# First cross-attention: four heads of 96 rows packed into three blocks of 128, and value and output products one slot later

## The chip, the cores and the metric

One core of one Trainium2 chip runs the whole program in one launch. The metric is the device time of one execution in microseconds (us). Three executions of the kernel before took 3001.57, 2995.85 and 2995.51 us; the median is 2995.85 us.

## The reference, cut to what matters

The program is a transformer of two layers over 32 sequences of 64 latent rows, 512 wide. Each layer is a cross-attention over 128 context rows per sequence, a self-attention and a feed-forward part. Only the first cross-attention is touched:

```
H, KV, HD = (16, 4, 96); G = H // KV          # four query heads share one key/value head
hidden = concatenate([context, latents], axis=1)   # 128 + 64 = 192 keys
q = (latents @ Wq.T).reshape(b, q_len, H, HD)
k = (hidden @ Wk.T).reshape(b, s_len, KV, HD)
v = (hidden @ Wv.T).reshape(b, s_len, KV, HD)
scores = einsum('bkgqd,bksd->bkgqs', q, k) / sqrt(HD)
attn = softmax(scores)
out = einsum('bkgqs,bksd->bkgqd', attn, v)
return out.reshape(b, q_len, H * HD) @ Wo.T
x = x + _L0_xattn_ref(_layernorm(x), ctx_4096, Wq, Wk, Wv, Wo)
```

## The kernel before, in words

Five stages run one after another on the same engines: first cross-attention (`X0`), self-attention (`A0`), feed-forward (`F0`), second cross-attention (`X1`, heads of 128), self-attention (`A1`), and then a closing feed-forward part. The latent rows `X` stay on the chip. Nearly every float32 operand is split into a high and a low bf16 part (`HI`, `LO`); a product is three matmuls (`PASSES`, line 1491): high by high, high by low, low by high.

`X0` runs over four key/value heads h, and within each over eight groups g of four sequences; heads 1 and 2 are one loop, heads 0 and 3 are written out. A group has six projections ("fills"), each into one of two PSUM banks in turn:

- q0 and q1: the queries of two heads each, 4 x 3 matmuls of 256 columns for each head with 96 stationary columns (24 matmuls a fill);
- kl and kc: keys of the latent rows (12 matmuls of 256 columns) and of the context (12 of 512);
- vc and vl: values of the context (48 matmuls of 96 columns) and of the latent rows (24 of 96).

ScalarE copies a fill out of PSUM as the high part (line 1056; vl in four pieces at line 1053), VectorE subtracts to get the low part (lines 1256, 1258, 1251), and only then is the bank free for the fill after next.

For each of the four sequences u of a group: TensorE computes the scores (6 matmuls of 192 columns); VectorE takes the maximum (line 1262); ScalarE the two exponentials with their sums (line 1064); VectorE the reciprocal (1266); GpSimd the normalisation (942); ScalarE the high copy (1073, step "top"); GpSimd two low parts (948, 949); SyncE issues a DMA that turns these probabilities (836); TensorE multiplies with the values ("pv", line 1567: five matmuls of 256 columns, that is four heads of 64 rows, into 96 PSUM partitions); ScalarE (1077) and VectorE (1271) split the product into `att`. For each two sequences TensorE makes the output product ("out": four heads, each three matmuls of 512 columns over 96 rows), and VectorE adds it to `X` (1276). The context is brought in by DMA (816), copied high by ScalarE (1041) and low by GpSimd (937), step "ctx". The layer-normed latent rows of a group come by DMA (827).

The order is written by hand as a list of slots, one for each (g, u), in `cross_slot`; every engine plays the same list in order and skips steps in which it has no part. A slot holds for TensorE, in this order: pv of sequence u; one early fill; the scores of sequence u + 3; at times a late fill; at times an out. Early and late fills by slot: slot 0 kc of the next group; slot 1 vc, then vl, of the next group; slot 2 q0, and slot 3 q1, then kl, of the group after next. "out" stands at the end of slot 2 (sequences 0 and 1) and of the next group's slot 0 (sequences 2 and 3). ScalarE has in a slot: pv copy, early fill copy, ctx copy, top, late fill copy, exponentials; VectorE: pv low, early fill low, maximum, late fill low, addition to `X`, reciprocal.

The waits that the prediction speaks of: kc waits for all four ctx low parts of its group, the last of which stands in slot 3. pv waits for its turned probabilities, for its bank to be free of the pv before, and SyncE does not turn the probabilities of u before pv of u - 2 has read the same buffer (semaphore `pv_full`). The head's Wo is split (lines 367 and 381) at the end of slot 1 of group 0, after the last out of the head before, and the first out of the head waits for it. In the last head the row steps of the next layer norm and the loading and splitting of the next stage's weights stand between these steps; in the first head the layer norm of rows 6 to 15.

Of the kernel before, what the change touches and what calls it, by code (L numbers as in the profile page):

```python
# [26 lines left out]
GB = 4  # L27
# [11 lines left out]
class Cross:  # L39


    def __init__(self, name, heads, hd):
# [4 lines left out]
        self.scale = float(hd) ** -0.5  # L47
        self.fills = [("q", n) for n in range(self.nh // 2)] + [("kc", 0), ("kl", 0), ("vc", 0), ("vl", 0)]
# [6 lines left out]
        else:  # L55
            self.chunks = [("wq", 0, KC), ("wk", 0, KC), ("wv", 0, KC), ("wo", 0, self.nh)]
# [71 lines left out]
def build(nc, a, out, layers=6):  # L128
    ctx = ExitStack()
    with ctx:  # L130
# [71 lines left out]
        for c, early, low, mid, late in ((X0, 0, None, None, None), (X1, 12392, 28776, 55872, 59968)):  # L202
# [4 lines left out]
            if c is X0:  # L207
                w.wq = [cv([m], BF16), cv([m], BF16)]
                w.wk, w.wv = cv([2, KC * c.hd], BF16), cv([2, KC * c.hd], BF16, 20992)
                w.wo = cv([2, c.nh * D], BF16)  # L210
# [4 lines left out]
                w.att = cv([GT, 2, c.nh * P], BF16)  # L215
# [18 lines left out]
        class SelfBufs:  # L234
# [59 lines left out]
                 "t_free pv_full pv_hi pv_free o_full o_free bias_in shifted summed top_ok plo_ok wo_in bq_in bk_in pt_go xg_go lo_go bias_lo bz_ok "  # L294
# [15 lines left out]
        once = ("ln_stat ln_mv ln_rstd ln_xn xr_hi xr_lo f1_ok wo_in bq_in bk_in pt_go xg_go lo_go bias_lo bz_ok ident_set ident_ok const_ok x_out bias_in wt_in gb_in wsum wsum_ps wm wt_ok nmr_ok ms_ok rms_ok z_ok am_ok sc_ok "  # L310
# [30 lines left out]
        def wchunk(c, part, name, i, n):  # L341
# [7 lines left out]
            d = w.wo[0:hd, part, :].rearrange("p (h m) -> p h m", h=c.nh)  # L349
            return d[:, i:i + n, :], hd, D  # L350
# [8 lines left out]
        def w_split_hi(act, c, n, h):  # L359
# [6 lines left out]
            d, stage = chunk_dst(c, HI, n)  # L366
            act.activation(d, stage, ACT.Copy).then_inc(sm["w_hi"], 1)  # L367

        def w_split_lo(dve, c, n, h):
# [11 lines left out]
            dve.tensor_tensor(lo, stage, hi, ALU.subtract).then_inc(sm["w_free"], 1)  # L381
# [37 lines left out]

        def latent_io(c, ps, par, part, b, j):  # L420

            return (ps[64 * b:64 * b + 64, 0:GT * c.hd].rearrange("p (t m) -> p t m", m=c.hd),
                    vl_view(c, par, part)[64 * j:64 * j + 64, :, b, :])

        def cross_slot(c, g, u, last):
# [3 lines left out]
            def put(what, n, ahead=0):  # L429
                if what in ("scores", "exp", "norm", "top"):  # L430
                    ahead, n = divmod(n, GB)
                if not (last and g + ahead >= NG):
                    order.append((what, n, g + ahead))
            if g < NG or not last:
# [3 lines left out]
                put("pv", u)  # L438
# [8 lines left out]
            if u == 0 and g > 0:  # L447
                put("out", 1, -1)
            if u == 2:
# [5 lines left out]
            if (g, u) == (0, 1):  # L455
# [3 lines left out]
        def cross_head(c, h, last):  # L459

            slots = []
            for g in range(NG):
                for at, u in ((g, 1), (g, 2), (g, 3), (g + 1, 0)):
                    slots.append([(c, what, n, h * NG + G, G % 2, h + G // NG, G % NG) for what, n, G in cross_slot(c, at, u, last)])
# [50 lines left out]
        def opening():  # L515
# [8 lines left out]
            slots = [first] + cross_rest(X0) + cross_head(X0, 0, False)  # L524
# [1299 lines left out]
```

## Time and profile before

| | |
|---|---|
| median of 3 runs | 2995.85 us |
| profiled execution | 3002.26 us |
| its span, first to last instruction | 3000.4 us |
| mean granted TensorE clock | 0.944 of 2.4 GHz |
| TensorE matmuls busy | 2649.3 us, 88% |
| VectorE, ScalarE, GpSimd busy | 54%, 50%, 51% |
| `X0` on the time axis | about 66 to 820 us |

Busy time of TensorE (PE) is a union of records, each of which reaches into the next, as matmuls are pipelined; how long a batch of matmuls takes is read from its start to the start of the next batch. PEld is the loading of stationary operands, which runs beside the matmuls. "Idle before" names what ended the idle time ahead of an instruction.

### The profile page before, as it was taken

How to read it: one execution, taken by the hardware profiler on the slowest of the kernel's cores; microseconds unless marked ns; L12 is line 12 of the kernel's file. 1: busy time of each engine (PE TensorE's matmuls, PEld its weight loads, DVE VectorE, ACT ScalarE, POOL GpSimd, SP SyncE). 2: the span in 40 equal slices, each digit the busy share in tenths (PEclk: the TensorE clock that was granted, in tenths of full speed). 3: DMA queues.
4: the chain of work that ended last, by engine and by line, in shares of the span. 5: the costliest groups of instructions: out<-in, count | busy, mean ns of one | idle time of the engine just before them, and what ended most of it. 6: DMA issues, size and time to landing. Idle time of an engine off the chain costs nothing.

```text
span 3000.4 us, 67983 instructions
## 1 busy us (share of the span) xinstructions
PE 2649.3 (88%) x26904; PEld 1901.3 (63%) x27058; DVE 1614.2 (54%) x2880; ACT 1486.9 (50%) x3654; POOL 1537.5 (51%) x1468
## 2 busy tenths in 40 slices
PE   4999999988888879998999999999999999957765
PEld 3777777777655556665776677676776676534442
DVE  3554444445678875664334433434334444568887
ACT  3665565555444442334555555545555555434346
POOL 3665555556555555555444444444444555545553
PEclk9999999999999999999999999999999999978777
DMA  6665544557545652333343434343434345433332
GB/s 199 146 146 111 128 116 116 122 129 149 137 84 116 128 114 81 92 96 76 86 116 84 109 83 116 89 109 82 116 85 112 76 113 127 94 71 89 63 67 71
DMA packets 628811, 318.26 MB, mean 106 GB/s; under 512 B 537348, under 2 KB 545412, under 8 KB 628488
## 3 DMA queue, kind: packets, MB, share of 16 engines
q1 hardware_dynamic: 628488, 313.82, 45.3%
q8 instruction: 220, 3.60, 0.5%
q14 instruction: 103, 0.84, 0.1%
HBM read 158.54 MB, written 25.17 MB: 61 GB/s over the span
## 4 chain that ended last, share of the span: by engine, by line
PE 63%; DVE 17%; ACT 6%; issue 5%; POOL 4%; DMA 3%; SPq 1%; ACTq 0%; DVEq 0%
PE bank L1491 57%; PE bank L1567 6%; DMA arena<-arena 2%; DVE arena L1343 2%; DVE arena L1338 2%; DVE arena L1348 2%; POOL arena L937 2%; DVE arena L381 1%; DVE arena L1321 1%; ACT arena L367 1%; DVE arena L1331 1%; ACT arena L1129 1%; ACT arena L1041 1%; ACT arena L1125 1%; ACT arena L1064 1%
## 5 line engine op out<-in xcount | busy, mean ns | idle before, releaser
L1491 PE MATMUL bank<-arena 128*128 128x512 bf16 (+6 forms) x9271 | 1276.0, 294 | 52.5 <-DVE arena L381 30.7
L1491 PEld LDWEIGHTS bank<-arena 128*128 128x128 bf16 (+2 forms) x9408 | 758.1, 100 | 514.3 <-issue 70.5
L1491 PE MATMUL bank<-xg,arena 128*128 128x256 bf16 (+1 forms) x7584 | 922.5, 280 | 70.2 <-DMA xg<-xn_scratch 35.9
L1491 PEld LDWEIGHTS bank<-xg,arena 128*128 128x128 bf16 (+1 forms) x7584 | 782.3, 107 | 171.1 <-issue 57.5
L942 POOL TENSOR_TENSOR arena<-arena 128x384 f32<-128x384 f32 (+1 forms) x256 | 308.3, 1204 | 513.2 <-DVE arena L1266 513.1
L937 POOL TENSOR_TENSOR arena<-arena 128x512 bf16<-128x512 f32 x256 | 305.6, 1195 | 423.3 <-ACT arena L1041 423.3
L1056 ACT ACTIVATE arena<-bank 128x512 bf16<-128x512 f32 (+3 forms) x384 | 211.5, 551 | 544.2 <-PE bank L1491 543.6
L1258 DVE TENSOR_TENSOR arena<-bank,arena 128x512 bf16<-128x512 f32 (+2 forms) x256 | 171.8, 672 | 395.2 <-ACT arena L1056 395.0
L1064 ACT ACTIVATE arena<-bank,arena 128x192 f32<-128x192 f32 x768 | 312.6, 419 | 77.8 <-DVE arena L1262 75.8
L1567 PE MATMUL bank<-arena 128*96 128x256 bf16 (+1 forms) x1280 | 254.5, 330 | 41.8 <-DMA arena<-arena 32.6
L1276 DVE TENSOR_TENSOR X<-bank,X 128x512 f32<-128x512 f32 x128 | 88.4, 691 | 341.9 <-PE bank L1491 341.9
L1077 ACT ACTIVATE arena<-bank 96x256 bf16<-96x256 f32 (+1 forms) x256 | 125.2, 489 | 281.7 <-PE bank L1567 281.6
L949 POOL TENSOR_TENSOR arena<-arena 128x256 bf16<-128x256 f32 (+1 forms) x256 | 233.8, 913 | 0.0
L973 POOL TENSOR_TENSOR arena<-arena 128x1024 f32<-128x1024 f32 x64 | 127.7, 1995 | 166.3 <-DVE arena L1350 166.3
L1567 PEld LDWEIGHTS bank<-arena 128*96 128x96 bf16 (+1 forms) x1280 | 131.8, 111 | 125.3 <-DMA arena<-arena 37.5
L1262 DVE TENSOR_REDUCE arena<-bank 128x2 f32<-128x384 f32 (+1 forms) x256 | 190.9, 746 | 0.1
L1271 DVE TENSOR_TENSOR arena<-bank,arena 96x256 bf16<-96x256 f32 (+1 forms) x256 | 141.7, 553 | 79.9 <-ACT arena L1077 73.3
L1073 ACT ACTIVATE arena<-arena 128x384 bf16<-128x384 f32 (+1 forms) x256 | 172.7, 675 | 15.2 <-POOL arena L942 15.2
L977 POOL TENSOR_TENSOR arena<-arena 128x1024 bf16<-128x1024 f32 x64 | 137.2, 2144 | 60.3 <-ACT arena L1135 60.3
L1041 ACT ACTIVATE arena<-arena 128x512 bf16<-128x512 f32 x256 | 158.2, 621 | 0.2 <-DMA arena<-in_ctxT 0.2
L1491 PE MATMUL bank<-arena,xg 128*128 128x128 bf16 (+3 forms) x2097 | 151.3, 227 | 6.7 <-DVE arena L1372 4.3
L1064 ACT ACTIVATION_READ_ACCUMULATOR arena<-bank,arena 128x1 f32 x768 | 156.6, 204 | 0.0
(132 smaller groups left out, 2593.8 us busy)
## 6 DMA issues: line engine op xcount, KB each, us to landing
arena<-in_ctxT SPq DMA_DIRECT2D x256, 256.0 KB, 3.5
xg<-xn_scratch SPq DMA_DIRECT2D x176, 256.0 KB, 3.5
xn_scratch<-arena SPq DMA_DIRECT2D x80, 256.0 KB, 3.0
wstage<-in_L_xattn_Wq SPq DMA_DIRECT2D x8, 1024.0 KB
wstage<-in_L_xattn_Wo SPq DMA_DIRECT2D x8, 1024.0 KB
arena<-arena SPq DMA_TRANSPOSE x320, 3.7
X<-in_x SPq DMA_DIRECT2D x4, 1024.0 KB, 10.7
out_x<-X SPq DMA_DIRECT2D x16, 256.0 KB, 2.0
```

What stands on the lines that cost most here:

```text
L937: pool.tensor_tensor(xb[c].cT[:, par, LO, n, :], xb[c].cstage[:, par, n, :], xb[c].cT[:, par, HI, n, :], ALU.subtract).then_inc(sm["ctx_ok ...
L942: pool.tensor_tensor(probs[:, n % 2], probs[:, n % 2], rinv[:, n % 2, 0:c.pairs].unsqueeze(2).to_broadcast([P, c.pairs, KEYS]), ALU.mult). ...
L949: pool.tensor_tensor(both[:, :, KEYS + L:2 * KEYS], p32[:, :, 0:S], both[:, :, 0:S], ALU.subtract).then_inc(sm["plo_ok"], 1)
L1041: act.activation(xb[c].cT[:, par, HI, n, :], xb[c].cstage[:, par, n, :], ACT.Copy).then_inc(sm["ctx_hi"], 1)
L1056: e = act.activation(dst, src, ACT.Copy, scale=c.scale if kind in ("kc", "kl") else 1.0)
L1064: e = act.activation(xb[c].probs[:, n % 2, j, :], score_view(c, n)[:, j // 2, j % 2, :], ACT.Exp, bias=negmax[:, n % 2, j:j + 1], scale=1. ...
L1073: act.activation(xb[c].xpb[:, n % 2, :, 0:KEYS], xb[c].probs[:, n % 2], ACT.Copy).then_inc(sm["top_ok"], 1)
L1258: e = dve.tensor_tensor(lo, src, hi, ALU.subtract)
L1262: dve.tensor_reduce(negmax[:, n % 2, 0:c.pairs].rearrange("p (s j) -> p s j", j=2), score_view(c, n), AX.X, ALU.max, negate=True).then_inc ...
L1271: dve.tensor_tensor(at[LO], pv_ps[0:c.hd, 0:c.nh * L].rearrange("p (h t) -> p h t", h=c.nh), at[HI], ALU.subtract).then_inc(sm["pv_free"], 1)
L1491: mm = pe.matmul(ps, stat(s), mov(m), start=first and n == 0, stop=last and n == 2, skip_group_check=True)
L1567: mm = pe.matmul(pv_ps[0:hd, 0:m], stat, turned[:, :, chunk, :], start=i == 0, stop=i == 4, skip_group_check=True)
```

## The change

For `X0` alone (`packed`), the four heads of 96 become three blocks of 128. Block i holds the 96 columns of head i and 32 of the columns of the fourth head.

- Wq is split into this order by two ScalarE and two VectorE operations in place of one each; Wo is loaded into it by two DMAs in place of one.
- q0 is blocks 0 and 1, q1 is block 2 alone, each with 128 stationary columns. The copy out of PSUM becomes three ScalarE and three VectorE operations for q0 and two and two for q1: the 32 rows of the fourth head are moved to their place beside the other heads'. The scores are as before.
- pv becomes 45 matmuls, each with 32 stationary columns, into four groups of 32 PSUM partitions: in five sets three matmuls of 128 columns and two of 64, in five more sets three and one of 64. The result stands as three blocks of 128 rows by 64 columns.
- out takes three blocks of 128 rows in place of four heads of 96: 9 matmuls for 12.
- pv of sequence u, and out, with all their copies, stand one slot later (`lag`): pv of u - 1 in slot u, out at the end of slots 3 and 1, the Wo split at the end of slot 2 of group 0, the next stage's row steps one slot later; the stage gets one more slot at its end. Scores, fills, ctx and top keep their places.

```
+        self.packed = hd == 96
+        self.lag = 1 if self.packed else 0
+        self.outs = 3 if self.packed else self.nh
...
+        def packings(c, part, n):
+            d, stage = chunk_dst(c, part, n)
+            if isinstance(c, Cross) and c.packed and c.chunks[n][0] == "wq":
+                d = d.rearrange("p k (i m) -> p k i m", i=3)
+                own = stage[:, :, 0:3 * c.hd].rearrange("p k (i m) -> p k i m", i=3)
+                fourth = stage[:, :, 3 * c.hd:4 * c.hd].rearrange("p k (i m) -> p k i m", i=3)
+                return [(d[:, :, :, 0:c.hd], own), (d[:, :, :, c.hd:P], fourth)]
+            return [(d, stage)]
...
+            if isinstance(c, Cross) and c.packed and c.chunks[n][0] == "wo":
+                act.wait_ge(sm["wo4_in"], 16 * (h + 1))
+            for d, stage in packings(c, HI, n):
+                e = act.activation(d, stage, ACT.Copy)
+            e.then_inc(sm["w_hi"], 1)
...
+        def packed_io(c, m, par, part):
+            n = 1 if m else 2
+            ps = proj_ps[m % 2][:, 0:n * GB * L].rearrange("p (h b t) -> p h b t", h=n, b=GB)
+            q = q_view(c, par, part)
+            io = [(ps[0:c.hd], q[:, :, 2 * m:2 * m + n, :].rearrange("p b h t -> p h b t"))]
+            for j in range(n):
+                i = 2 * m + j
+                io.append((ps[c.hd:P, j], q[32 * i:32 * i + 32, :, 3, :]))
+            return io
...
-                put("pv", u)
+                put("pv", u - c.lag)
...
-            if u == 0 and g > 0:
+            elif u == 0:
+                put("pv", -c.lag)
+            if u == c.lag:
                 put("out", 1, -1)
-            if u == 2:
+            if u == 2 + c.lag:
                 put("out", 0)
...
-            if (g, u) == (0, 1):
+            if (g, u) == (0, 1 + c.lag):
                 order += [("w", n, 0) for n in c.out_w]
...
+            if last and c.lag:
+                G = h * NG + NG - 1
+                slots.append([(c, "out", 1, G, G % 2, h, NG - 1)])
...
-            return [(where + 4 * g + (1 if n == 0 else 3), g * GT + n, s) for g in range(NG) for n in range(GT)]
+            return [(where + 4 * g + (1 if n == 0 else 3) + c.lag, g * GT + n, s) for g in range(NG) for n in range(GT)]
...
+                    sp.dma_start(stage[0:c.hd], heads[0:3 * c.hd].rearrange("(i p) m -> p i m", i=3)).then_inc(w_in[n % 2], 16)
+                    sp.dma_start(stage[c.hd:P], heads[3 * c.hd:4 * c.hd].rearrange("(i p) m -> p i m", i=3)).then_inc(sm["wo4_in"], 16)
...
+                        elif kind == "q" and c.packed:
+                            for src, dst in packed_io(c, m, par, HI):
+                                e = act.activation(dst, src, ACT.Copy)
...
+                first, third, fourth = (0, slice(0, 2 * L)), (1, slice(0, L)), (1, slice(L, 2 * L))
+                moved = [(slice(v * L, (v + 1) * L), fourth, 3, v, i) for v in range(3) for i in range(5)]
+                packed_pv = []
+                for i in range(5):
+                    packed_pv += [(slice(0, 2 * L), first, r, r, i) for r in range(3)] + moved[2 * i:2 * i + 2]
+                for i in range(5):
+                    packed_pv += [(slice(2 * L, 3 * L), third, r, r, i) for r in range(3)] + moved[10 + i:11 + i]
...
+                        if kind == "q" and c.packed:
+                            for j in range(1 if m else 2):
+                                i = 2 * m + j
+                                for k in range(KC):
+                                    mm = product(ps[:, j * GB * L:(j + 1) * GB * L], lambda s: w(wq, s, k, i * P, (i + 1) * P),
+                                                 lambda s: xg[:, par, :, s, k, :], k == 0, k == KC - 1)
...
+                        if c.packed:
+                            for cols, mov, r, v, i in packed_pv:
+                                stat, chunk = terms[i]
+                                mm = pe.matmul(pv_ps[32 * r:32 * r + 32, cols], stat[:, 32 * v:32 * v + 32], turned[:, mov[0], chunk, mov[1]],
+                                               start=i == 0, stop=i == 4, skip_group_check=True)
+                            mm.then_inc(sm["pv_full"], 1)
+                            return
...
-                        for q_ in range(c.nh):
-                            mm = product(out_ps[:, :], lambda s: att[0:hd, n, s, q_ * P:(q_ + 1) * P],
-                                         lambda s: wo[0:hd, s, q_ * D:(q_ + 1) * D], q_ == 0, q_ == c.nh - 1)
+                        for q_ in range(c.outs):
+                            mm = product(out_ps[:, :], lambda s: att[:, n, s, q_ * P:(q_ + 1) * P],
+                                         lambda s: wo[:, s, q_ * D:(q_ + 1) * D], q_ == 0, q_ == c.outs - 1)
```

## Rows read from the trace of the kernel before

**Rows 1.** Busy times on the page: busy us (share of the span) and instructions

```profile
PE 2649.3 (88%) x26904; PEld 1901.3 (63%) x27058; DVE 1614.2 (54%) x2880; ACT 1486.9 (50%) x3654; POOL 1537.5 (51%) x1468
```

**Rows 2.** Busy times by stretch; columns PE, PEld, DVE, ACT, POOL, clock, DMA share, GB/s

```profile
632.00:800.00 168.00, 151.29 (x1346) 118.06 (x1346) 98.95 (x214) 93.40 (x254) 102.95 (x128) 0.94 0.60 136
72.00:800.00 728.00, 689.02 (x6560) 548.41 (x6558) 368.07 (x822) 419.46 (x1187) 416.13 (x537) 0.98 0.56 127
```

**Rows 3.** TensorE's matmuls, timeline: start us, record us, what (times)

```profile
386.83 5.88 PE L1491 MATMUL bank<-arena 128*96 128x512 bf16 x30
...
399.82 3.25 PE L1491 MATMUL bank<-arena 96*128 96x192 bf16 x18
402.91 0.71 PE L1567 MATMUL bank<-arena 128*96 128x256 bf16 x5
403.46 2.78 PE L1491 MATMUL bank<-xg,arena 128*96 128x256 bf16 x24
406.08 0.66 PE L1491 MATMUL bank<-arena 96*128 96x192 bf16 x6
406.58 1.48 PE L1491 MATMUL bank<-xg,arena 128*96 128x256 bf16 x12
...
408.67 5.88 PE L1491 MATMUL bank<-arena 128*96 128x512 bf16 x30
414.39 0.71 PE L1567 MATMUL bank<-arena 128*96 128x256 bf16 x5
414.93 2.70 PE L1491 MATMUL bank<-arena 128*128 128x96 bf16 x54
```

**Rows 4.** Waits of TensorE from 72 to 800 us: total, times, longest

```profile
PE bank L1567 <- DMA arena<-arena: 16.6, 14, 5.0
PE bank L1491 <- DVE arena L381: 8.7, 4, 2.8
PE bank L1567 <- DVE arena L1271: 5.6, 5, 1.9
PE bank L1491 <- POOL arena L937: 2.7, 13, 0.7
```

**Rows 5.** The self-attention's matmuls of 32 stationary columns, timeline of TensorE

```profile
994.78 0.27 PE L1613 MATMUL bank<-row,arena 128*128 128x256 bf16 x1
994.98 0.56 PE L1661 MATMUL bank<-arena 128*32 128x64 bf16 x48
...
1018.54 0.56 PE L1661 MATMUL bank<-arena 128*32 128x64 bf16 x48
1019.03 0.72 PE L1491 MATMUL bank<-xg,arena 128*128 128x256 bf16 x5
```

**Rows 6.** The copies behind slot 3's q1, timeline of ScalarE, VectorE and GpSimd

```profile
406.28 0.59 ACT L1056 ACTIVATE arena<-bank 96x512 bf16<-96x512 f32 x1 [2.24 <-PE bank L1491]
406.77 0.62 ACT L1041 ACTIVATE arena<-arena 128x512 bf16<-128x512 f32 x1
406.90 0.69 DVE L1258 TENSOR_TENSOR arena<-bank,arena 96x512 bf16<-96x512 f32 x1 [2.24 <-ACT arena L1056]
407.47 1.15 POOL L937 TENSOR_TENSOR arena<-arena 128x512 bf16<-128x512 f32 x1 [2.45 <-ACT arena L1041]
```

**Rows 7.** ScalarE and VectorE, groups by shape, 72 to 800 us: busy us, mean ns

```profile
L1064 ACT ACTIVATE arena<-bank,arena 128x192 f32<-128x192 f32 x248 | 101.5, 414 | 41.1 <-DVE arena L1262 40.3
L1053 ACT ACTIVATE arena<-bank 64x192 bf16<-64x192 f32 x124 | 40.2, 324 | 4.7 <-PE bank L1491 1.0
L1262 DVE TENSOR_REDUCE arena<-bank 128x2 f32<-128x384 f32 x124 | 67.5, 544 | 0.0
L1251 DVE TENSOR_TENSOR arena<-bank,arena 64x192 bf16<-64x192 f32 x124 | 44.1, 355 | 41.3 <-ACT arena L1053 40.0
```

**Rows 8.** A late transpose in the last head, timeline of SyncE

```profile
646.26 0.57 SPq L780 DMA_DIRECT2D wstage<-in_L_attn_Wq  x1
...
650.28 1.42 SPq L836 DMA_TRANSPOSE arena<-arena  x1
```

**Rows 9.** The same, timeline of TensorE

```profile
658.92 1.30 PE L1567 MATMUL bank<-arena 128*96 128x256 bf16 x5 [4.99 <-DMA arena<-arena]
```

**Rows 10.** The Wo split at the second loop head, timelines of ScalarE, VectorE

```profile
446.78 1.90 ACT L367 ACTIVATE arena<-wstage 96x2048 bf16<-96x2048 f32 x1
448.71 2.29 DVE L381 TENSOR_TENSOR arena<-wstage,arena 96x2048 bf16<-96x2048 f32 x1 [1.07 <-ACT arena L367]
```

More of the change, by code:

```diff
@@ L55, in __init__ @@
         else:
-            self.chunks = [("wq", 0, KC), ("wk", 0, KC), ("wv", 0, KC), ("wo", 0, self.nh)]
+            self.chunks = [("wq", 0, KC), ("wk", 0, KC), ("wv", 0, KC), ("wo", 0, self.outs)]
         self.nw = len(self.chunks)
@@ L348, in wchunk @@
                 return d[:, i:i + n, :], P, hd
-            d = w.wo[0:hd, part, :].rearrange("p (h m) -> p h m", h=c.nh)
-            return d[:, i:i + n, :], hd, D
+            rows = P if c.packed else hd
+            d = w.wo[0:rows, part, :].rearrange("p (h m) -> p h m", h=c.outs)
+            return d[:, i:i + n, :], rows, D
+        def packings(c, part, n):
[6 more added lines that the diff above has]
+            return [(d, stage)]
         def chunk_dst(c, part, n):
@@ L380, in w_split_lo @@
                 return
[L381 removed]
+            for (hi, stage), (lo, _) in zip(packings(c, HI, n), packings(c, LO, n)):
+                e = dve.tensor_tensor(lo, stage, hi, ALU.subtract)
+            e.then_inc(sm["w_free"], 1)
         def stage_of(slot, rows, n, m):
@@ L423, in latent_io, with cross_slot @@
                     vl_view(c, par, part)[64 * j:64 * j + 64, :, b, :])
-        def cross_slot(c, g, u, last):
+        def cross_slot(c, g, u, last, first=False):
             order = []
             def put(what, n, ahead=0):
-                if what in ("scores", "exp", "norm", "top"):
+                if what in ("scores", "exp", "norm", "top", "pv"):
                     ahead, n = divmod(n, GB)
-                if not (last and g + ahead >= NG):
+                if not (last and g + ahead >= NG or first and g + ahead < 0):
                     order.append((what, n, g + ahead))
@@ L463, in cross_head @@
                 for at, u in ((g, 1), (g, 2), (g, 3), (g + 1, 0)):
-                    slots.append([(c, what, n, h * NG + G, G % 2, h + G // NG, G % NG) for what, n, G in cross_slot(c, at, u, last)])
+                    slots.append([(c, what, n, h * NG + G, G % 2, h + G // NG, G % NG) for what, n, G in cross_slot(c, at, u, last, first)])
+            if last and c.lag:
+                G = h * NG + NG - 1
+                slots.append([(c, "out", 1, G, G % 2, h, NG - 1)])
             return slots
@@ L1251, in step @@
                                 e = dve.tensor_tensor(latent_io(c, proj_ps[n % 2], par, LO, b, j)[1], src, hi, ALU.subtract)
+                        elif c.fills[n][0] == "q" and c.packed:
+                            for (src, hi), (_, lo) in zip(packed_io(c, c.fills[n][1], par, HI), packed_io(c, c.fills[n][1], par, LO)):
+                                e = dve.tensor_tensor(lo, src, hi, ALU.subtract)
                         else:
```

31 lines of the change are left out of this document (16 added, 15 removed).

## The prediction

> **What bounds the kernel now.** I read the page's busy times first [rows 1]: TensorE is busy 88% of the span, no other engine over 54%. As that is a mean over unlike stages, the busy times by stretch come next [rows 2]. In the first cross-attention, 72 to 800 us, TensorE is busy 689.0 of 728 us (95%) at a granted clock of 0.98 of 2.4 GHz; ScalarE has 58%, GpSimd 57%, VectorE 51%. Then the timeline of TensorE [rows 3], read from start to start: one group of four slots, from the kc at 386.83 to the kc at 408.67, takes 21.84 us, and its matmuls follow each other with next to no gap. So here a matmul less is time less, until another engine's chain ends later. The waits [rows 4] say what else is there: 16.6 us in 14 waits of pv for turned probabilities, 8.7 us in four waits for a Wo split, 5.6 us for VectorE's low part of the pv before, 2.7 us of kc for GpSimd's last context part.
>
> **Part by part.** The stage has 32 groups, 64 outs and 128 pvs.
>
> *q.* 24 matmuls take 2.62 us (403.46 to 406.08) [rows 3], 0.109 us each. The rows show 96 stationary columns; with 128 the same 256 columns stream. A 128-wide matmul of 256 columns has a record of 0.27 us [rows 5]; of the batch here the last one's is 2.78 - 23 x 0.109 = 0.27 us too, so I price them alike. q1 loses 12: 1.31 us a group, 32 times: **-41.9 us**.
>
> *out.* The 18 matmuls at 399.82 last until 402.91, 3.09 us; six of them are scores, which take 0.50 us (406.08 to 406.58); so twelve of 512 columns take 2.59 us [rows 3]. A quarter less is 0.65 us, 64 times: **-41.4 us**. Both are full prices only while TensorE is the bound, which it is in the rows named.
>
> *pv.* Now five matmuls, 0.55 us (402.91 to 403.46) [rows 3]. The new 45 have no row of their own; the nearest is the self-attention's product, 48 matmuls of 32 stationary and 64 moving columns, in twelve sets of four that run side by side: 0.49 us from 1018.54 to the next work at 1019.03 [rows 5], 0.041 us a set, leaving that mode included. Entering it costs too: the 256-column matmul at 994.78 is followed after 0.20 us, not 0.109 [rows 5], so 0.09 us. The five new sets with one 64-column moving part cost 5 x 0.041 = 0.20 us. In the other five, three matmuls stream 128 columns; 64 more columns are a quarter of the step from 256 to 512 columns (0.216 - 0.109 = 0.107), 0.027 us, so 5 x 0.068 = 0.34 us. With the entry 0.63 us, 0.08 more than now: **+10 us**. The ends: below, 45 at the pace of the 48, 0.46 us, is -12 us; above, all 45 one after another (15 of 0.055, 30 of 0.027 us) is 1.64 us, +140 us. I take the value nearest to the row.
>
> *The later slot.* What turns u's probabilities still needs the same copies, and is now also held until pv of u - 2, 0.63 us into the slot after; but pv reads it a slot later, 3.7 to 6 us. The 16.6 us of waits [rows 4] are mostly under 2 us, and the longest, 5.0 us, is a transpose issued at 650.28 behind a weight load of 1 MB from 646.26 and read at 658.92 [rows 8, 9]. A slot covers nearly all of it. I take 12 us, and 2 more for the clock, whose mean is 0.94 in the last head against 0.98 over the stage [rows 2]: **-14 us** (ends: 0 and -22). What stands behind that wait on SyncE (context loads three groups ahead, row loads two ahead, weights, row steps) moves with it by under a slot and is read later than that. The outs and VectorE's additions to X move with the pvs; nothing of the next stage reads them within a slot.
>
> *The copies of q.* q0 takes three ScalarE and three VectorE operations for one and one, q1 two and two for one. For those of 32 rows the nearest are vl's pieces, 0.32 and 0.36 us [rows 7]; I take 0.35 and 0.38. That adds about 1.0 us to each engine a group, against 19.7 us: their shares stay under 70%. But a chain gets longer than its cover. Counted from the start of slot 2: pv 0.63, q0 2.62, 0.20 until the copy starts (406.08 to 406.28) [rows 3, 6], ScalarE 0.49 + 2 x 0.35 to 4.64, VectorE 0.65 + 2 x 0.38 to 6.05, maximum 0.54 and exponentials 2 x 0.41 with their sums [rows 7] to 7.5; then in ScalarE's order pv copy, q1 copies to 8.6, ctx 0.62 to 9.2, and GpSimd's part 1.15 us [rows 6] to 10.4. TensorE, without waits, reaches kc at 3.75 (slot 2) + 5.69 (slot 3: 0.63 + 1.31 + 0.50 + 1.31 + 1.94) + 0.63 = 10.07. So kc waits some 0.35 us where it now waits 2.7 us in 13 times: **+6 us** (ends -3, if TensorE is late, and +48, if the chain is 1.5 us longer). The chain is caught up within kc's own 2.6 us.
>
> *The Wo split.* It waits for the last out of the head before, now in slot 1, and the first out in slot 3 waits for it; 1.90 + 2.29 us now [rows 10], three quarters of that with 1536 columns for 2048. Slot 2 is shorter than slot 1 or 2 were, so 0.7 us more each of four times: **+3 us** (-4 to +8). The pv copy, q1 copy and ctx copy behind it on ScalarE wait as long, under the out.
>
> *First and last head.* VectorE has layer norms and, in the last, splits of 2.29 us [rows 10] between its steps: 99.0 of 168 us [rows 2], and would have about 75% of a shorter time; in-order steps there will hold TensorE more often than the five times of now [rows 4]. **+6 us** (0 to +16). The slot added at the end: **+1 us** (0 to +3), as the next stage's fills stand in those slots.
>
> The sum: -41.9 - 41.4 + 10 - 14 + 6 + 3 + 6 + 1 = -71.3 us. The profiled execution took 3002.3 us, 1.9 around its span of 3000.4, so 2931; it is 6.4 us above the median of the three runs, 2995.85, and against that the time is **2925 us**.
>
> **The rivals.**
>
> A. *The copies become the bound.* If ScalarE's and VectorE's chain behind q0 is 1 us longer than I count (three PSUM reads in strided rows, a later context part), each of 32 groups waits 1 us more: 2925 + 32 = 2957 us. For it: that chain ends within 0.4 us of TensorE already. Against: TensorE waits under 3 us in all for ctx today [rows 4]. The Trainium skill, "TensorEngine Tiling (Array Packing)", PSUM Bottleneck, says the same in general: tiling speeds up the matmuls but not the copies out of PSUM, which may become the bottleneck.
>
> B. *Everything beside the matmuls is hidden.* pv at its lower end (-12 for +10), no price for copies, splits and heads (-15): 2925 - 22 - 15 = 2888, and halfway 2906 us. For it: the shares of the other engines.
>
> C. *The 45 small matmuls do not run side by side.* Then pv costs 1.64 us and the time is 2925 - 10 + 140 = 3055 us, slower than before. The rest of the sum is -81 us, 0.63 us a pv, so this decides from a pv of 1.18 us on. Against it: 48 such matmuls in 0.49 us [rows 5], 0.010 us each, where one of them alone streams for 0.027; what differs is that two of 64 columns follow each other in one group of partitions while three of 128 run. A milder form stands in the Trainium skill, "TensorE: Matmul & The Clock Gate", Wait — 56ns, not 53.3ns?: a matmul never starts sooner than about 25 ns after the one before, however small. By that figure (an estimate) a pv would take 1.13 us, and the time would be 2925 - 10 + 74 = 2989 us. The trace does not agree: 0.010 us from start to start [rows 5].
>
> **How the numbers follow.** Forecast, 2908 to 2944 us: 0.59. B, below 2908: 0.15. A, 2944 to 2975: 0.18. C: 0.02 at 2989 and 0.03 at 3055, and 0.03 for a stall that I do not see, from 2975 to above the time before. The range 2898 to 2960 leaves out part of B, A's far end and C. This kernel's measurement tells a change from none at about 0.2%, 6 us. Faster: 0.59 + 0.15 + 0.18, 0.02 for 2989 (just over the 6 us) and 0.01 of the unseen stall, 0.95; same: 0.01 of that stall; slower: 0.03 of C and 0.01 of that stall, 0.04.
>
> **What would show it.** In the profile after: q 36 matmuls a group and out 9, start to start 3.93 and 1.94 us; a pv of 45 matmuls 0.5 to 0.7 us from its first to the next work; waits of TensorE for turned probabilities under 5 us; kc's wait for GpSimd a few tenths in most groups; a group of 19.5 to 20 us; the later stages unchanged. Wrong if a group stays above 20.8 us, if pv takes over 1 us, or if waits for ScalarE's or VectorE's copies appear in every slot.

## The result, and the profile after

The changed kernel took **2965.8 us** (median of four runs, 2960.97 to 2968.21) against 2996.6 us for the kernel before on the same chip: a ratio of 0.9891 [0.9877, 0.9905]. The forecast was 2925 us, its range 2898 to 2960. The direction was right; of the 71 us forecast, 31 came. The profiled execution of after took 2968.2 us (span 2966.3), 2.4 us above its median.

The page of after, busy times, to be read against [rows 1]:

```profile
PE 2597.7 (88%) x31602; PEld 1815.5 (61%) x31602; DVE 1641.1 (55%) x2980; ACT 1513.6 (51%) x3754; POOL 1540.9 (52%) x1468
```

TensorE's busy time is 51.6 us less, but the span fell by only 34.1: TensorE stands still for 17.5 us more. VectorE and ScalarE each have 27 us more work. The busy times of the stage (after, columns as in [rows 2]):

```profile
632.00:800.00 168.00, 139.02 (x2327) 99.86 (x2326) 106.50 (x232) 95.18 (x252) 101.68 (x117) 0.93 0.65 140
72.00:800.00 728.00, 658.93 (x11419) 487.83 (x11408) 414.42 (x956) 457.98 (x1308) 430.77 (x549) 0.96 0.63 136
```

In these 728 us TensorE is now busy 659 us, not 689, and the mean granted clock fell from 0.98 to 0.96. The stage's last kc stands at 732 us, before at 775, so the window holds 43 us more of what follows it, and the busy times of VectorE and ScalarE in it cannot be set against [rows 2]. From the stage's first to its last kc TensorE is busy 626.4 of 689.0 us, before 686.7 of 735.1. The timeline of TensorE over slots 2 and 3 of one group, counterpart of [rows 3]:

```profile
398.43 0.62 PE L1630 MATMUL bank<-arena 128*32 128x128 bf16 x45
399.24 2.78 PE L1538 MATMUL bank<-xg,arena 128*128 128x256 bf16 x24 [0.19 <-DMA xg<-xn_scratch]
401.85 0.66 PE L1538 MATMUL bank<-arena 96*128 96x192 bf16 x6
402.44 0.62 PE L1630 MATMUL bank<-arena 128*32 128x128 bf16 x45
403.00 1.48 PE L1538 MATMUL bank<-xg,arena 128*128 128x256 bf16 x12
404.32 0.66 PE L1538 MATMUL bank<-arena 96*128 96x192 bf16 x6
405.16 1.51 PE L1538 MATMUL bank<-xg,arena 128*96 128x256 bf16 x12 [0.18 <-DVE arena L1298]
406.50 2.10 PE L1538 MATMUL bank<-arena 128*128 128x512 bf16 x9
408.54 0.62 PE L1630 MATMUL bank<-arena 128*32 128x128 bf16 x45
409.45 2.79 PE L1538 MATMUL bank<-arena 128*96 128x512 bf16 x12 [0.29 <-DVE arena L1303]
```

What the matmuls cost is as forecast: q0 and q1 take 2.61 + 1.32 = 3.93 us from start to start (3.93 forecast), the nine of out 2.04 us to the pv behind them (1.94 forecast, and 0.09 to enter the pv's mode), and the 45 of a pv are followed by the next work after 0.56 us. Before a pv, six scores are followed after 0.59 us, not 0.50, so that entry is 0.09 us, and a pv costs 0.65 us with it (0.63). Now look at the two brackets. After six scores kl would start at 404.82; it starts at 405.16, once VectorE has written q0's low parts. After a pv of 0.56 us kc would start at 409.10; it starts at 409.45. A group in the middle of a head, from kc to kc, takes 20.2 us, where its matmuls alone need some 19.45 and before took 21.8.

The waits of TensorE from 72 to 800 us (total, times, longest), against [rows 4]:

```profile
PE bank L1538 <- DMA xg<-xn_scratch: 17.1, 10, 3.8
PE bank L1538 <- DVE arena L399: 12.9, 4, 3.3
PE bank L1630 <- DVE arena L1318: 12.6, 10, 2.4
PE bank L1538 <- DVE arena L1303: 7.0, 21, 0.4
PE bank L1630 <- DMA arena<-arena: 4.3, 2, 3.3
...
PE bank L1538 <- DVE arena L1298: 3.0, 16, 0.3
```

The waits of pv for turned probabilities fell from 16.6 to 4.3 us, as forecast. In their place stand waits for row loads (17.1 us), which were no row of mine, more for VectorE's low part of the pv before (12.6 us, before 5.6), and small waits for q's and kc's copies in nearly every group (from start to start; the view lists waits over 0.15 us alone). The Wo split (12.9 us, before 8.7) is about as long as forecast. The window leaves out both ends of the stage: from 38 to 835 us the kernel before waits 26.7 us in 16 waits for turned probabilities, after 5.1 in 3.

The copies behind q0, timelines of ScalarE, VectorE and GpSimd in the same group, against [rows 6]:

```profile
402.13 1.37 ACT L1097 ACTIVATE arena<-bank 96x512 bf16<-96x512 f32 x3 [2.68 <-PE bank L1538]
403.54 1.57 DVE L1298 TENSOR_TENSOR arena<-bank,arena 96x512 bf16<-96x512 f32 x3 [3.07 <-ACT arena L1097]
405.13 0.56 DVE L1309 TENSOR_REDUCE arena<-bank 128x2 f32<-128x384 f32 x1
405.73 0.42 ACT L1108 ACTIVATE arena<-bank,arena 128x192 f32<-128x192 f32 x1 [1.16 <-DVE arena L1309]
406.75 0.77 ACT L1097 ACTIVATE arena<-bank 96x256 bf16<-96x256 f32 x2
407.54 0.63 ACT L1082 ACTIVATE arena<-arena 128x512 bf16<-128x512 f32 x1
408.24 1.16 POOL L978 TENSOR_TENSOR arena<-arena 128x512 bf16<-128x512 f32 x1 [0.49 <-ACT arena L1082]
```

Read it as one chain: q0's last matmul ends, three ScalarE copies end at 403.50, three VectorE operations at 405.11 (kl starts 0.05 us later), maximum, exponentials, q1's copies, the context's copy, and GpSimd's part ends at 409.40 (kc starts 0.05 us later). It is 10.97 us after slot 2's start at 398.43; I had counted 10.4. In this group 0.25 us of it is a wait of q0 for its rows (399.24, where a pv of 0.56 us would let it start at 398.99), which delays TensorE as much as the chain.

### The profile page after: what moved, and what is told of

It reads as the page before. It is cut to its first block, busy times and chain, and to the rows that moved or that the text cites. A ratio compares the mean times of both kernels' runs of the same rounds, so it can differ in the third digit from the quotient of the medians.

```text
span 2966.3 us, 77437 instructions
## 1 busy us (share of the span) xinstructions
PE 2597.7 (88%) x31602; PEld 1815.5 (61%) x31602; DVE 1641.1 (55%) x2980; ACT 1513.6 (51%) x3754; POOL 1540.9 (52%) x1468
## 4 chain that ended last, share of the span: by engine, by line
PE 60%; DVE 20%; ACT 7%; issue 6%; DMA 3%; POOL 2%; SPq 1%; ACTq 0%; DVEq 0%
PE bank L1538 54%; PE bank L1635 4%; DVE arena L1390 2%; DVE arena L1385 2%; DVE arena L1395 2%; DMA xg<-xn_scratch 2%; DVE arena L399 2%; DVE arena L1298 2%; ACT arena L1108 1%; ACT arena L1097 1%; DVE arena L1368 1%; ACT arena L383 1%; DVE arena L1378 1%; DVE arena L1309 1%; PE bank L1630 1%
## 5 line engine op out<-in xcount | busy, mean ns | idle before, releaser
L1538 PE MATMUL bank<-arena 128*128 128x512 bf16 (+5 forms) x9216 | 1265.9, 294 | 54.6 <-DVE arena L399 33.3
L1538 PEld LDWEIGHTS bank<-arena 128*128 128x128 bf16 (+2 forms) x9216 | 737.1, 100 | 501.9 <-issue 66.5
L1538 PE MATMUL bank<-xg,arena 128*128 128x256 bf16 (+1 forms) x7200 | 892.1, 283 | 97.6 <-DMA xg<-xn_scratch 50.3
L1538 PEld LDWEIGHTS bank<-xg,arena 128*128 128x128 bf16 (+1 forms) x7200 | 721.6, 103 | 228.0 <-issue 62.2
L1100 ACT ACTIVATE arena<-bank 128x512 bf16<-128x512 f32 (+2 forms) x320 | 173.8, 544 | 398.8 <-PE bank L1538 397.9
L1305 DVE TENSOR_TENSOR arena<-bank,arena 128x512 bf16<-128x512 f32 (+1 forms) x192 | 127.9, 666 | 273.9 <-ACT arena L1100 273.9
L1121 ACT ACTIVATE arena<-bank 128x192 bf16<-128x192 f32 (+1 forms) x256 | 119.2, 466 | 232.5 <-PE bank L1635 216.3
L1318 DVE TENSOR_TENSOR arena<-bank,arena 128x192 bf16<-128x192 f32 (+1 forms) x256 | 133.0, 520 | 65.9 <-ACT arena L1121 62.8
L1635 PE MATMUL bank<-arena 128*128 128x512 bf16 x640 | 161.2, 383 | 7.3 <-DMA arena<-arena 6.4
L1173 ACT ACTIVATE arena<-arena 128x1024 f32<-128x1024 f32 x64 | 67.6, 1056 | 180.6 <-DVE arena L1390 180.6
```

Of the source, the lines that this page charges most:

```text
L1100: e = act.activation(dst, src, ACT.Copy, scale=c.scale if kind in ("kc", "kl") else 1.0)
L1318: dve.tensor_tensor(at[LO], pv_ps[:, 0:c.outs * L].rearrange("p (h t) -> p h t", h=c.outs), at[HI], ALU.subtract).then_inc(sm["pv_free"], 1)
L1538: mm = pe.matmul(ps, stat(s), mov(m), start=first and n == 0, stop=last and n == 2, skip_group_check=True)
L1635: mm = pe.matmul(pv_ps[0:hd, 0:m], stat, turned[:, :, chunk, :], start=i == 0, stop=i == 4, skip_group_check=True)
```

## The experiments

All ratios are against the kernel before on the same chip, with the 95% interval; times are medians of four or five runs.

**The parts alone.** The packing without the later slot (pack_only), and the later slot without the packing (lag_only):

```diff
 # pack_only
-        self.lag = 1 if self.packed else 0
+        self.lag = 0
 # lag_only (and att, wo, pv copies over c.hd rows again)
-        self.packed = hd == 96
-        self.lag = 1 if self.packed else 0
+        self.packed = False
+        self.lag = 1 if hd == 96 else 0
```

> The packing alone: q, out and value product in three blocks, but every step in its old slot (lag 0). Theory S (the later slot only moved the lateness of the DMA queue and of SyncE from the value product to the row loads): TensorE waits about 16 us for turned probabilities as before the change, under 3 us for row loads (17.1 us in 10 waits with the change), and the time is within 8 us of the changed kernel's 2966. Rival P (my forecast: the later slot is worth 14 us): waits for turned probabilities 20 us or more and the time about 2980.

> The later slot alone: value product, out and the Wo split one slot later, heads of 96 unpacked. Theory S: waits for turned probabilities fall from 16.6 us to under 5, waits for row loads or half-clock time come in their place, and the time is within 6 us of the kernel before (2997). Rival P: about 2983, as forecast for that part.

pack_only took 2981.9 us, 0.9941 [0.9918, 0.9964]; lag_only 2961.9 us, 0.9883 [0.9866, 0.9899]. The later slot alone brings 35 us, more than the whole change; the packing alone, for which my sum without the slot has 57, brings 15. pack_only came out as its rival P has it; lag_only is 21 us under the lower of its two expectations, so both missed. TensorE's longest rows of waits, 72 to 732 us, first of pack_only (its longest alone), then of lag_only:

```profile
PE bank L1630 <- DMA arena<-arena: 43.2, 35, 5.3
```

```profile
PE bank L1635 <- DVE arena L1318: 7.6, 5, 2.3
PE bank L1538 <- DVE arena L399: 6.2, 4, 1.6
PE bank L1538 <- DMA xg<-xn_scratch: 5.5, 3, 2.1
```

Shorter matmuls alone make the chain that turns the probabilities late, for more than a quarter of the pvs. With the slot, and long matmuls, every steady group of lag_only is 21.6 us with no wait, and the granted clock of the stage, 0.99, is the highest here, with out_three's below:

```profile
72.00:800.00 728.00, 697.96 (x6809) 561.70 (x6811) 386.73 (x860) 430.22 (x1204) 430.40 (x544) 0.99 0.57 135
```

**The row loads.** Are the 17 us of waits for row loads time that can be had back? rows_early issues them one slot earlier in SyncE's order, from the second head on:

```diff
-                if u == 0:
+                if u == 0 and (first or not c.lag):
                     put("xin", 0, 2)
+                if u == 3 and c.lag and not first:
+                    put("xin", 0, 3)
```

> The changed kernel, but from the second head on the load of a group's latent rows stands one slot earlier in SyncE's order, ahead of the transpose that now waits for the later value product. Theory S-queue (SyncE's own order made the row loads late): waits for row loads fall from 17.1 us to under 7 (those of the first head stay), half-clock time falls with them, and the time is about 2952 to 2958. Rival S-DMA (the DMA queues are late behind the 1 MB weight loads whatever SyncE's order): no change beyond 4 us, 2966.

2962.1 us, 0.9891 [0.9872, 0.991]: no gain that can be told from none. Between the stage's first and last kc the waits for rows fell from 18.9 to 7.3 us, and those for VectorE's low part of pv rose from 5.8 to 16.5. The wait moved: SyncE's order did make the row loads late, but the 2952 to 2958 us expected of that did not come. (The profiled execution, 2951.5 us, was the shortest of four.)

**The copies of q.** few_copies is after without the 32-row copies of the fourth head (ScalarE's and VectorE's), from the third group on; that part of q is then left stale. few_high leaves out ScalarE's alone, few_low VectorE's alone.

```diff
-                            for src, dst in packed_io(c, m, par, HI):
+                            for src, dst in packed_io(c, m, par, HI)[0:1 if late else 3]:
...
```

(VectorE's loop over the low parts is cut short in the same way.)

> The changed kernel without the copies of the fourth head's 32 rows (ScalarE and VectorE) past the first two groups; the fourth head's queries then stay those of the first groups. Theory Q (the extra copies of q hold the banks of kl and kc): the waits of kl and kc for VectorE's low parts, start to start some 0.35 us each a group, go, and the time is 15 to 25 us less, 2941 to 2951. Rival: those waits come from the shorter slots themselves and stay; under 6 us less.

> The changed kernel without ScalarE's copies of the fourth head's 32 rows past the first two groups (VectorE's low parts of them stay and subtract old high parts). Leaving out both engines' pieces took 42 us off the changed kernel (2924). If the two engines' pieces lie one behind the other in the same chain (bank of kl, maximum, exponentials, q1 copies, context part), each is worth about half: 2940 to 2950. If ScalarE's order alone decides: under 2935.

> The changed kernel without VectorE's low parts of the fourth head's 32 rows past the first two groups (ScalarE's high copies stay). One chain: about half of the 42 us, 2940 to 2950. ScalarE alone: 2960 or more.

few_copies took **2924.3 us**, 0.9761 [0.974, 0.9782]: 41.5 us under after, about twice the 15 to 25 us expected. That it is also the forecast's time is chance, as the last part shows. Its TensorE, two slots of a group:

```profile
302.88 0.66 PE L1539 MATMUL bank<-arena 96*128 96x192 bf16 x6
303.47 0.62 PE L1631 MATMUL bank<-arena 128*32 128x128 bf16 x45
304.03 1.49 PE L1539 MATMUL bank<-xg,arena 128*128 128x256 bf16 x12
305.35 0.66 PE L1539 MATMUL bank<-arena 96*128 96x192 bf16 x6
305.84 1.48 PE L1539 MATMUL bank<-xg,arena 128*96 128x256 bf16 x12
...
309.19 0.62 PE L1631 MATMUL bank<-arena 128*32 128x128 bf16 x45
309.75 3.28 PE L1539 MATMUL bank<-arena 128*96 128x512 bf16 x18
```

kl now follows the scores after 0.49 us, not 0.84, and kc the pv after 0.56, not 0.91: the two waits, 0.70 us together, are gone, and a steady group takes 19.4 us. few_high took 2936.9 us, 0.9789 [0.9765, 0.9813], few_low 2944.6 us, 0.9832 [0.9813, 0.9851]; either half alone brings the steady group to 19.4 or 19.5 us, so both engines' halves stand in the one chain. Their gains (29 and 21 us) overlap: together they are more than 41.5. few_low is what one chain would give; few_high lies between its two expectations.

**The end of that chain.** ctx_first puts the context's copy of slot 3 ahead of q1's copies on ScalarE:

```diff
+                if u == 3 and c.lag:
+                    put("ctx", u, 2)
                 for n, ahead in c.early[u]:
                     put("fill", n, ahead)
-                put("ctx", u, 2)
+                if not (u == 3 and c.lag):
+                    put("ctx", u, 2)
```

> The changed kernel with slot 3's context copy ahead of its q1 copies in ScalarE's and GpSimd's order. If kc's wait of 0.35 us a group (named after VectorE's low part of kl, which ends within 0.05 us of GpSimd's context part) is for the context part behind the q copies, it goes: groups of 19.8 for 20.2 us, 2952 to 2958. If it is for a VectorE copy: groups stay at 20.2 us, 2966.

2960.1 us, 0.9884 [0.9863, 0.9904]. The kc of a group now follows its pv after 0.55 us:

```profile
398.17 0.62 PE L1633 MATMUL bank<-arena 128*32 128x128 bf16 x45
398.72 3.29 PE L1541 MATMUL bank<-arena 128*96 128x512 bf16 x18
```

The steady group fell from 20.2 to 19.8 us, so kc's wait, which the profile puts down to VectorE's L1303, was for the context part (GpSimd's, 0.05 us ahead of kc above). In the whole time 6 us less lies within the spread of the runs (2947 to 2967), and the 2952 to 2958 us expected did not come.

**Without the packing of q.** out_packed packs pv and out alone, in the later slot, q as before; out_lag0 is the same in the old slots.

```diff
-                        if kind == "q" and c.packed:
+                        if kind == "q" and False:
...
```

(In the same way Wq's split and ScalarE's and VectorE's copies of q are as before.)

> The changed kernel with q as before the change (four heads of 96, 48 matmuls, one copy a fill and engine): only the value product and out are packed, and the slot is later. Against the later slot alone (2962): out saves 41 us, the value product costs 13 of it. Theory Q (the packed q costs in copies, waits and clock about what it saves in matmuls): 2934 to 2950, faster than the changed kernel's 2966 though TensorE has 384 matmuls of 256 columns more. Rival T (the tiles of the value product are what costs): 2960 or more, as the tiles are all there.

> Only the value product and out packed, and every step in its old slot. If packing and later slot add up (the slot 35 us, this packing 21 us at the later slot), 2975. If the shorter slots make TensorE wait more for turned probabilities where pv stands in its old slot: those waits above 25 us and 2980 or more.

out_packed took **2940.5 us** (2939.8 to 2942.2), 0.9812 [0.9796, 0.9829]: 25 us better than the whole change. Packing q as well loses 25 us, though its matmuls save 42. Set few_copies beside it: there q's matmuls are packed and nearly all the extra copies are gone, and it is 16 us under out_packed, not 42. So the copies are not the whole price of packing q; some 26 us of what its matmuls save are not seen in the time even without them. A steady group of out_packed is 20.8 us, without a wait. out_lag0 took 2985.1 us, 0.996 [0.9943, 0.9977], with 43.3 us of waits for turned probabilities in 31 (72 to 800 us); so the later slot is worth 45 us here, 35 without any packing, and 16 with all of it.

**The last head.** What holds out_packed there is to be seen in its timeline of SyncE, and then of TensorE:

```profile
635.21 1.22 SPq L877 DMA_TRANSPOSE arena<-arena  x1
636.47 8.95 SPq L809 DMA_DIRECT2D wstage<-in_L_attn_Wo  x16
645.58 1.23 SPq L833 DMA_TRANSPOSE arena<-xr  x1
...
648.50 1.22 SPq L877 DMA_TRANSPOSE arena<-arena  x1
...
650.85 0.92 SPq L868 DMA_DIRECT2D xg<-xn_scratch  x2
```

```profile
652.17 0.62 PE L1630 MATMUL bank<-arena 128*32 128x128 bf16 x45 [0.81 <-DMA arena<-arena]
654.92 2.79 PE L1538 MATMUL bank<-xg,arena 128*96 128x256 bf16 x24 [2.14 <-DMA xg<-xn_scratch]
...
660.72 0.99 PE L1630 MATMUL bank<-arena 128*32 128x128 bf16 x45 [2.50 <-DVE arena L1318]
```

Sixteen DMA issues of the next stage's Wo hold SyncE for 9 us; the transposes and the row load behind them are late, and TensorE waits for each, then for VectorE. Five kernels take these apart: the row loads earlier (out_rows), this and a second buffer for Wo with the middle heads written out (out_all), the next stage's splits right behind the pv copies (out_splits), the sixteen issues over four slots (out_wo4), and rows, splits and issues together (out_three).

```diff
 # out_splits
-                slots[where] += each(c, "w", 0, [n])
+                pv = [i for i, e in enumerate(slots[where]) if c is A0 and e[0:2] == (X0, "pv")]
+                if pv:
+                    slots[where][pv[0] + 1:pv[0] + 1] = each(c, "w", 0, [n])
...
 # out_wo4
-                    slots[where + 1] += each(c, "load", 0, [n + 2])
+                    if c is A0 and c.chunks[n + 2][0] == "wo":
+                        for r in range(KC):
+                            slots[where + 1 + r] += each(c, "load", 0, [(n + 2, r)])
...
 # out_all
+                w.wo2 = Carve(64064)([2, c.outs * D], BF16, 69184)
...
```

> As out_packed, and the row loads one slot earlier in SyncE's order from the second head on. Waits for row loads under 8 us; if those waits and the half clock behind them are worth what they last, 5 to 15 us under out_packed; if others take their place, within 4 us of it.

> As out_rows, and Wo has a second buffer, so that a head's Wo is split in the last group of the head before (the two middle heads are written out for that, not a loop). The three or four waits of out for the Wo split (12.9 us with the change, some with half clock behind them) go: 10 to 20 us under out_rows. If VectorE's order behind the moved split costs as much: within 4 us.

> The best so far (only value product and out packed, later slot: 2940.5), with the splits of the next stage's weights in the last head moved from the end of their slot to right behind the copies of the value product, where ScalarE and VectorE wait for the fill. If the last head (167 us from its first to its last kc, where 146 would do) is held by those splits ahead of the value product's low part (four waits of about 2.4 us, and half clock behind them): 8 to 15 us less, 2926 to 2933. If row loads and turned probabilities hold it: within 4 us of 2940.

> Value product and out packed, later slot (2940.5), and SyncE's 16 DMAs that load the next stage's Wo spread over four slots, four in each. If their 9 us in a row make the transposes and row loads behind them late: the group that takes 27 to 31 us in the last head falls to about 23, and the time by 4 to 9 us, 2932 to 2936. If the DMA queues are late there whoever issues: within 4 us.

> As out_wo4, with the row loads one slot earlier and the next stage's splits right behind the copies of the value product as well. Each of these two alone changed nothing (2939.3, 2939.4). If the holds in the last head stood in for each other, all three together give 10 to 16 us, 2925 to 2930; if the head is held by the DMA queues or by VectorE's whole work, no more than out_wo4.

out_rows 2939.3 us (0.9807 [0.979, 0.9823]), out_all 2940.4 (0.9809 [0.979, 0.9828]) and out_splits 2939.4 (0.9815 [0.9797, 0.9834]) cannot be told from out_packed; the gains of 5 us and more that some of them were to bring did not come. out_wo4 took 2933.9 us, 0.9781 [0.9752, 0.981], as expected: the group of 27.8 us fell to 23.3, the last head from 167.2 to 162.9. Its interval still overlaps out_packed's, so the gain rests on the last head's groups. out_three took 2930.7 us, 0.9776 [0.9747, 0.9804], its last head 160.4. So rows and splits bring next to nothing alone, and some 3 us, within the noise, beside the issues.

**All together.** full_all is after (q packed) with ctx_first, the rows earlier, the second Wo buffer, the splits and the issues spread.

> The changed kernel with packed q, and with all that took a wait away: slot 3's context copy first, row loads earlier, a second Wo buffer, splits behind the copies of the value product, the Wo load of the next stage spread. If the packed q costs through its place in the order, it pays now: 2920 to 2930, under out_three. If ScalarE's and VectorE's copies cost by their own work in every head: above out_three, 2935 to 2950.

**2924.9 us** (2918.7 to 2928.0), 0.9753 [0.9722, 0.9785]: the lowest median with nothing left out, ahead of both kernels, and where it was expected if packed q costs through its place in the order. Against out_three, which has q unpacked (2928.9 to 2932.1), it is 6 us better, though the intervals overlap: with the waits around it taken away, the packing of q, which loses 25 us in the kernel after, no longer loses. Its steady group is 19.7 us, and heads two to four take 159.4, 158.9 and 158.0 us, against 167.3, 174.3 and 168.9 in after. The first head keeps its 178.6 (after 178.5); out_packed has 170.0 there. TensorE's waits from 72 to 260 us show what is left:

```profile
PE bank L1558 <- DMA xg<-xn_scratch: 8.2, 4, 4.6
PE bank L1558 <- DVE arena L400: 3.5, 1, 3.5
```

## Why the prediction was wrong

**The step that failed is the copies of q: "+6 us (ends -3, if TensorE is late, and +48, if the chain is 1.5 us longer)".** Taken away alone they are worth 41.5 us, near my upper end. The measured 2965.8 us lies in rival A's range, 2944 to 2975, to which I gave 0.18. The sum itself was short: 0.35 us in 32 groups, less the 2.7 us of before, is 8.5 us, not 6. And two things were mis-sized in it.

First the chain: 10.97 us from slot 2's start to its end, not 10.4. q0 was over 0.17 us later than counted (0.25 us for the row wait ahead of it, less 0.07, as pv's entry lies ahead of the start that I counted from), its copy started 0.28 us behind it, not 0.20, and the 32-row copies take 0.38 and 0.43 us (mean below), not 0.35 and 0.38. Without the row wait the chain is 10.72 us against TensorE's own 10.07 that I had counted; that difference and the 0.05 us to the start of kl or kc are the 0.70 us of the two waits. I looked for one wait, kc's; kl's wait for q0's low part was not in my sum at all, although the operations that it is for were. kl 0.35 and kc 0.35 us are 0.70 us a group, some 15 to 20 us over the plain groups. That is rival A, "the copies become the bound", in a smaller size for each group than its 1 us. What the Trainium skill says in "TensorEngine Tiling (Array Packing)", PSUM Bottleneck, that copies out of PSUM may become the bottleneck, agrees with these 0.70 us. None of my three signs of being wrong came: the group is 20.2 us, a pv 0.65, and the waits stand in two slots of four. They looked at the plain groups alone, and most of the miss lies outside of them.

Second, what the copies do where VectorE and ScalarE have other work: at head changes and in the first and last head. Groups at head changes take 24.4 to 30.8 us in after, 21.4 to 26.3 in few_copies; the first head has 11 us of the 41.5 (178.5 to 167.5 us). One execution says little there: rows_early, whose first head is the same as after's, has 173.6 us in its trace. The copies also come back as clock: by the trace's clock records TensorE ran at 1.2 GHz for 58 us between the stage's first and last kc in after, for 27 us in few_copies (41 before, 10 in lag_only). That these 31 us cost up to 15 is an estimate (half of a stretch in which TensorE never stops).

ScalarE and VectorE copies of half the columns in 96 and in 32 rows (after, 72 to 800 us, busy us and mean ns):

```profile
L1298 DVE TENSOR_TENSOR arena<-bank,arena 32x256 bf16<-32x256 f32 x90 | 38.4, 427 | 1.2
L1097 ACT ACTIVATE arena<-bank 32x256 bf16<-32x256 f32 x90 | 34.0, 378 | 1.1
...
L1298 DVE TENSOR_TENSOR arena<-bank,arena 96x256 bf16<-96x256 f32 x30 | 12.5, 417 | 5.0 <-ACT arena L1097 5.0
L1097 ACT ACTIVATE arena<-bank 96x256 bf16<-96x256 f32 x30 | 11.3, 377 | 0.6 <-PE bank L1538 0.6
```

A third of the rows costs the same. 34.0 and 38.4 us of copies in 30 groups are what the fourth head's place in the block costs each engine; q1's own copies and pv's are smaller than before, and the whole comes to the 27 us above.

**q, out and pv: priced right, not gained in full.** -41.9, -41.4 and +10 hold by the timeline, each within 0.02 us of a batch (the entry counted once, with pv). What failed beside them is the condition that I set, "full prices only while TensorE is the bound": it holds in the plain groups, but over the stage q's matmuls without their copies bring 16 of 42 us (out_packed to few_copies), and out and pv 21 of some 25, 0.79 us in each of 32 groups (lag_only to out_packed). full_all's 2924.9 us is no proof of the sum either, as it holds five changes that the forecast did not have.

**The later slot, "-14 us": too small by itself.** Alone it measured -35. I priced 12 us of waits and 2 of clock; over the whole stage (38 to 835 us) the waits for turned probabilities fell from 26.7 to 3.8 us, and with them went most of the 41 us at 1.2 GHz, and parts of the Wo and kc waits. With everything packed it measured -16, near my number by chance; that the copies fill the room that it gives is an argument, not a run.

**First and last head, "+6 us": too small.** From lag_only to few_copies the steady group fell by 2.14 us, 66 us over 31 groups; the time fell by 37.5. By the traces 9 us of the rest are missing in the first head, 7 in the last, 6 in the middle ones, and 3 ahead of the first kc. This error and that of the later slot nearly cancel, by luck: few_copies is 72 us under before, and my sum without the copies was 77. In the last head SyncE's sixteen issues are a part of it (out_wo4, 7 us by the medians and 4.3 in the last head's trace), but 162.9 us is still far from seven plain groups, 145.5. In the first head of after the longest waits are for the row loads and q0's copies (7.3 us in four, 8.1 in two); of the rows I had said that what stands behind the moved wait "is read later than that". It is not: q0 waited for rows ten times. But rows_early and out_rows show that the rows alone cost next to nothing; what waits behind them is due at nearly the same time. One term I did not have: the stage's first kc comes at 41.8 to 43.2 us in the eight kernels with q packed, at 39.5 to 40.9 in the nine without; why is not shown.

**Wo split and added slot: as forecast.** The split takes 1.48 + 1.76 us (1.43 + 1.72), and TensorE waits 12.9 us for it (8.7 + 3). Timelines of ScalarE, VectorE and TensorE at the second loop head, after, against [rows 10]:

```profile
432.61 1.48 ACT L383 ACTIVATE arena<-wstage 128x1536 bf16<-128x1536 f32 x1
434.12 1.76 DVE L399 TENSOR_TENSOR arena<-wstage,arena 128x1536 bf16<-128x1536 f32 x1 [1.21 <-ACT arena L383]
435.93 3.80 PE L1538 MATMUL bank<-arena 128*128 128x512 bf16 x9 [3.19 <-DVE arena L399]
```

From the stage's last kc to the end of the span lag_only takes 2226.2 us, before 2225.4: 0.8 us for the added slot. The profiled execution of after takes 2234.1 there, few_copies 2227.1 and full_all 2223.8; what after loses is not the slot, and no run takes it apart.

**Rivals B and C: refuted.** A pv costs 0.65 us, so the 45 run side by side, and the copies are not free. The milder form of C, 1.13 us, is refuted with it.

**Still open.** Why the first head of full_all stays at 178.6 us with q packed and falls to 167.5 without the copies: TensorE waits for row loads there, and no run moved them in the first head; with 5 us between two executions of the same first head, a part of the difference may be spread. And rows_early and ctx_first spread by 17 and 20 us from run to run, lag_only and out_packed by 2.3; no run tells why.

## What to carry to other kernels

Packing that saves matmuls but puts a slice into other partitions is paid on the engines that empty PSUM, with a whole operation for each slice; add those up on the chain that ends at the next matmul, and list every reader of it, not only the last. Packing without such copies (here pv and out) kept most of its gain; packing with them paid only after the waits around it were gone (full_all). Where a stage has small waits everywhere, giving them room first (here one slot) can be worth more than fewer matmuls, and a wait that is removed is only gained if the next one behind it is not due at the same time.

## What the runs showed of the hardware

- Matmuls of 32 stationary columns in four column groups run side by side: a pv of 45 took 0.56 us to the next work, 0.012 us each. In the trace of after the first three of a set, in three column groups, start 2 to 5 ns apart, the one in the fourth group 3 to 16 ns behind, and a set starts 28 to 30 ns (64 moving columns) or 55 to 66 ns (128) after the one before. The Trainium skill, "TensorE: Matmul & The Clock Gate", Wait — 56ns, not 53.3ns?, has a floor of about 25 ns from start to start. The trace does not agree with it across column groups, and does not go below it within one. Entering such tiles cost 0.09 us.
- A PSUM copy of 256 columns costs the same over 32 rows as over 96: 378 and 377 ns on ScalarE, 427 and 417 ns on VectorE.
- Sixteen DMA issues in a row hold SyncE's queue for 8.95 us, 0.56 us each (out_packed), and what stands behind them in its order is issued only then.
- A wait can cost twice: in after, the out that waited 3.19 us for its Wo split ran its nine matmuls in a record of 3.80 us, where others take 2.10; the trace's clock records show 1.2 GHz for 3.4 us from just after its start.
